# Attention heads normalised with tokens on partitions, and Wo a third of a tile later

**Trace summary.** How to read it: one execution, slowest core, us unless ns; L and a number is a source line. 1 busy time by engine, 2 the same in 40 slices (tenths; PEclk the granted TensorE clock), 3 DMA queues, 4 the chain that set the end, 5 groups by cost and what they waited for, 6 DMA issues and landing times.

```text
span 713.9 us, 12684 instructions
## 1 busy us (share of the span) xinstructions
PE 644.1 (90%) x4740; PEld 440.9 (62%) x4740; DVE 431.1 (60%) x1028; ACT 283.4 (40%) x431; POOL 129.6 (18%) x216
## 2 busy tenths in 40 slices
PE   3629999999997999989998698999999999999994
PEld 2324454554544444544444387888888888888884
DVE  0525757775648675785684536665656565656566
ACT  2005646564643554554567225222222222222221
POOL 2211226552122322521103110101010101010000
PEclk8557979997977897996899799999999999999998
DMA  6381342321413114121000000000000000000000
GB/s 138 55 222 31 62 104 34 74 64 28 75 32 45 31 33 75 19 36 24 3 2 2 1 1 0 2 16 1 11 6 2 15 1 16 1 16 1 16 1 29
DMA packets 44555, 23.65 MB, mean 33 GB/s; under 512 B 35792, under 2 KB 41040, under 8 KB 43600
## 3 DMA queue, kind: packets, MB, share of 16 engines
q1 hardware_dynamic: 44496, 22.85, 15.4%
HBM read 16.29 MB, written 6.29 MB: 32 GB/s over the span
## 4 chain that ended last, share of the span: by engine, by line
PE 75%; DVE 7%; issue 4%; SPq 4%; DMA 3%; POOL 3%; ACT 3%; ACTq 0%; DVEq 0%; POOLq 0%
PE pX L739 16%; PE pV L588 10%; PE pX L723 8%; PE pX L725 8%; PE pX L724 8%; PE pX L552 4%; PE pX L513 4%; DVE mp L947 3%; PE pM L626 2%; ACT probs L802 2%; PE pV L601 2%; PE pX L564 2%; PE pX L525 2%; PE pX L543 2%; PE pM L607 2%
## 5 line engine op out<-in xcount | busy, mean ns | idle before, releaser
L947 DVE TENSOR_REDUCE mp<-pX 128x4 f32<-128x1024 f32 (+4 forms) x128 | 149.8, 1186 | 115.1 <-PE pX L517 94.3
L802 ACT ACTIVATE probs<-pX 128x1024 f32<-128x1024 f32 x152 | 150.9, 1023 | 104.6 <-PE pX L543 73.6
L1032 DVE TENSOR_TENSOR probs<-probs,pX 128x512 f32<-128x512 f32 x128 | 87.3, 683 | 118.0 <-PE pX L725 114.8
L850 ACT ACTIVATE probs<-pX 128x512 f32<-128x512 f32 x128 | 76.5, 599 | 205.7 <-PE pX L725 205.7
L739 PEld LDWEIGHTS pX<-wd_sb,probs 128*128 128x128 f32 x1024 | 124.8, 192 | 5.4
L739 PE MATMUL pX<-wd_sb,probs 128*128 128x128 f32 x1024 | 125.0, 276 | 0.0
L588 PE MATMUL pV<-probs,vx 128*32 128x512 f32 (+1 forms) x736 | 96.3, 623 | 1.4 <-ACT probs L800 1.4
L552 PE MATMUL pX<-q,kx 50*128 50x512 f32 x248 | 64.9, 521 | 17.5 <-DMA q<-stage 12.2
L513 PE MATMUL pX<-kx,q 48*128 48x512 f32 (+4 forms) x256 | 66.7, 520 | 15.0 <-DMA q<-q_scr 12.1
L1041 DVE SCALAR_TENSOR_TENSOR z<-pX,wt,z 128x128 f32<-128x128 f32 x256 | 71.7, 342 | 1.4 <-PE pX L739 1.4
L723 PE MATMUL pX<-xh,gh 128*128 128x512 f32 x128 | 56.7, 443 | 2.6 <-DVE probs L1032 2.5
(11 more groups left out here) (119 smaller groups left out, 794.9 us busy)
## 6 DMA issues: line engine op xcount, KB each, us to landing
q<-q_scr SPq DMA_DIRECT2D x48, 128.0 KB, 4.7
xt<-xT SPq DMA_DIRECT2D x8, 512.0 KB, 4.9
q_scr<-qh SPq DMA_DIRECT2D x32, 64.0 KB, 2.2
q_scr<-ql SPq DMA_DIRECT2D x32, 64.0 KB, 2.2
q<-stage SPq DMA_DIRECT2D x128, 2.0 KB
out<-z SPq DMA_DIRECT2D x8, 256.0 KB, 2.3
wd_sb<-wd SPq DMA_DIRECT2D x1, 1024.0 KB, 13.2
raw<-wg SPq DMA_DIRECT2D x2, 512.0 KB, 5.6
```

Source lines behind the costliest of these rows:

```text
L802: act.activation(dst, src[:], ACT.Exp).then_inc(exp_done, 1)
L850: act.activation(sg[:, n % 2, :], pX[0][:, n % 2, :], ACT.Silu).then_inc(sg_done, 1)
L947: dve.tensor_reduce(mp[:, t % 2, 0, :, i, :], src[:, :, 0:2 * n].rearrange("p r (c v k) -> p r v c k", v=NV, k=32), AX.XY, ALU.max).then_i ...
L1032: dve.tensor_tensor(hid[:, n % 4, :], sg[:, n % 2, :], pX[1][:, n % 2, :], ALU.mult).then_inc(h_done, 1)
```

**Timings so far.**

| what | value |
|---|---|
| median of 2 runs | 708.28 us (703.41 to 713.15) |
| the profiled execution's own time | 715.72 us |
| span of the profiled execution | 713.9 us |
| TensorE (PE) busy | 644.1 us, 90% |
| VectorE (DVE) busy | 431.1 us, 60% |
| ScalarE (ACT) busy | 283.4 us, 40% |
| GpSimd (POOL) busy | 129.6 us, 18% |
| granted TensorE clock, whole run | 0.894 of full speed |

**Reference program.**

```python
attn = jax.nn.softmax(scores, axis=-1)
out = jnp.einsum('bskgw,bswkd->bskgd', attn, V_win)
out = out.reshape(B, S, HQ * HEAD_DIM)
return out @ Wo.T
...
x = _layernorm(x + _L0_attn_ref(x, L0_attn_Wq, L0_attn_Wk, L0_attn_Wv, L0_attn_Wo), axis=-1)
x = _layernorm(x + _L0_ffn_ref(x, L0_ffn_kernel_router_DE, L0_ffn_kernel_gating_EDF, L0_ffn_kernel_up_EDF, L0_ffn_kernel_down_EFD), axis=-1)
```

**Change tried.** The copy to po now orders its columns by group of heads. `sums` uses po, one group at a time, as the weights and 36 constant columns as the moving operand, so that tokens lie on partitions and each group has 32 features and 4 denominators. The reciprocal is taken of 16 columns, and the multiplication broadcasts each to 8 features. TensorE turns the result (`turn_heads`), ScalarE copies it to SBUF, and `output` (Wo) runs early in the next step. The residual addition and its statistics move with it, and the steps of the layer norm, the turning of normalised tiles, the router's logits and the routing are one step later; one more step runs beside the expert products.

```diff
-TAIL_END = NT + 9
+TAIL_END = NT + 10
...
-        rden = sb("rden", [P, P])
-        attT = sb("attT", [P, P])
+        rden = sb("rden", [P, G * KV])
+        att = sb("att", [P, P])
+        attT = sb("attT", [P, 2, P])
...
-        MOE_STEPS = {max(2 * i - 1, 0): NT + i for i in range(TAIL_END - NT)}
+        MOE_STEPS = {(i if i < 3 else 2 * i - 3): NT + i for i in range(TAIL_END - NT)}
...
             def sums(t):
                 pe.wait_ge(oT_done, t + 1)
-                for at, cols in ((0, C_ADD), (P, C_DREP)):
-                    for g in range(G):
-                        mm = pe.matmul(pV[32 * g:32 * g + 32, at:at + P], cst[:, cols:cols + 32],
-                                       po[:].rearrange("p (c g t) -> p c g t", c=4, g=G)[:, :, g, :], start=at == 0, stop=True, skip_group_check=True)
+                for g in range(G):
+                    mm = pe.matmul(pV[:, 36 * g:36 * g + 36], po[:, g * P:(g + 1) * P], cst[:, C_ADD:C_ADD + 36],
+                                   start=g == 0, stop=True, skip_group_check=True)
                 mm.then_inc(nd_psum, 1)
 
+            def turn_heads(t):
+                pe.wait_ge(att_done, t + 1)
+                pe.transpose(pM[:, 384:512], att[:], ident).then_inc(m_psum, 1)
+
             def output(t):
-                pe.wait_ge(att_done, t + 1)
-                pe.matmul(pM[:, 256:384], attT[:], wo_sb[:], start=True, stop=True,
-                          skip_group_check=True).then_inc(y_psum, 1)
+                return pe.matmul(pM[:, 256:384], attT[:, t % 2, :], wo_sb[:], start=True, stop=True,
+                                 skip_group_check=True)
...
-                if has(s + 1) or x_tile(s) is not None:
-                    wait(pe, z_done, min(s - 1, NT))
-                    at = SMALL["nm", s + 1] if has(s + 1) else SMALL["x1T", x_tile(s)]
-                    wait(pe, m_evac, at - 1)
+                if has(s + 1) or has(s - 2) or x_tile(s) is not None:
+                    wait(pe, m_evac, max((SMALL[key] for key in SMALL if STEP_OF[key] < s), default=0))
+                    wait(pe, z_done, min(s - 2, NT))
+                if has(s - 2):
+                    output(s - 2).then_inc(y_psum, 1)
...
                 if has(s - 1):
-                    wait(pe, m_evac, max((SMALL[key] for key in SMALL if STEP_OF[key] <= s), default=0))
-                    output(s - 1)
+                    wait(pe, z_done, s - 1)
+                    wait(pe, m_evac, SMALL["att", s - 1] - 1)
+                    turn_heads(s - 1)
...
-                    act.copy(po[:], pV[:]).then_inc(oT_done, 1)
+                    act.copy(po[:].rearrange("p (g c t) -> p c g t", g=G, c=4),
+                             pV[:].rearrange("p (c g t) -> p c g t", g=G, c=4)).then_inc(oT_done, 1)
...
+                if 0 <= s - 1 < NT:
+                    act.wait_ge(m_psum, SMALL["att", s - 1])
+                    wait(act, y_psum, s - 2)
+                    act.copy(attT[:, (s - 1) % 2, :], pM[:, 384:512]).then_inc(m_evac, 1)
                 exps(s, 4)
...
-                    dve.reciprocal(rden[:], pV[:, P:2 * P]).then_inc(den_done, 1)
+                    nd = pV[:, 0:4 * 36].rearrange("p (g e) -> p g e", g=G)
+                    dve.reciprocal(rden[:].rearrange("p (g v) -> p g v", g=G), nd[:, :, 32:36]).then_inc(den_done, 1)
...
-                    dve.tensor_tensor(attT[:], pV[:, 0:P], rden[:], ALU.mult).then_inc(att_done, 1)
+                    dve.tensor_tensor(att[:].rearrange("p (g v e) -> p g v e", g=G, v=KV),
+                                      nd[:, :, 0:32].rearrange("p g (v e) -> p g v e", v=KV),
+                                      rden[:].rearrange("p (g v o) -> p g v o", g=G, v=KV).broadcast_to([P, G, KV, HD]),
+                                      ALU.mult).then_inc(att_done, 1)
```

More of the change, by code:

```diff
@@ L44 @@
 C_ADD = C_REV + E
-C_DREP = C_ADD + 32
-C_SEL = C_DREP + 32
+C_DEN = C_ADD + 32
+C_SEL = C_DEN + KV
 C_VSEL = C_SEL + 2
@@ L124, in ln_group @@
 def ln_group(s):
-    m = (s - 5) // 4
-    return m if (s - 5) % 4 == 0 and 0 <= m < NGR else None
+    m = (s - 6) // 4
+    return m if (s - 6) % 4 == 0 and 0 <= m < NGR else None
 def x_tile(s):
-    t = s - 6
+    t = s - 7
     return t if 0 <= t < NT else None
 def lg_group(s):
-    m = (s - 10) // 4
-    return m if (s - 10) % 4 == 0 and 0 <= m < NGR else None
+    m = (s - 11) // 4
+    return m if (s - 11) % 4 == 0 and 0 <= m < NGR else None
 def rt_batch(s):
-    m = (s - 15) // 8
-    return m if (s - 15) % 8 in (0, 1) and 0 <= m < NT // RT_TILES else None
+    m = (s - 16) // 8
+    return m if (s - 16) % 8 in (0, 1) and 0 <= m < NT // RT_TILES else None
 def projected(s):
@@ L168 @@
         SMALL["lg", lg_group(s_)] = len(SMALL) + 1
+    if 0 <= s_ - 1 < NT:
+        SMALL["att", s_ - 1] = len(SMALL) + 1
     for key_ in SMALL:
@@ L683, in step @@
                 if lg_group(s) is not None:
+                    pe.wait_ge(z_done, min(s - 1, NT))
                     pe.wait_ge(m_evac, SMALL["lg", lg_group(s)] - 1)
@@ L829, in step @@
                     m = rt_batch(s)
-                    if (s - 15) % 8 == 0:
+                    if (s - 16) % 8 == 0:
                         act.wait_ge(rt_ops, m * RT_OPS + 2)
@@ L962, in negated, with residual, aggregate @@
                                   AX.X, ALU.max, negate=True).then_inc(nm_done, 1)
+            def residual(t):
+                if 0 <= t < NT:
+                    if t == 0:
+                        dve.wait_ge(s_z, 16)
+                    dve.wait_ge(y_psum, t + 1)
+                    read = max((SMALL[key] for key in (("nm", t + 3), ("x1T", t - 5)) if key in SMALL), default=0)
+                    wait(dve, m_evac, read)
+                    dve.tensor_tensor(tile(t), pM[:, 256:384], tile(t), ALU.add).then_inc(z_done, 1)
+                    if t >= 4:
+                        dve.wait_ge(mv_done, t - 3)
+                    dve.wait_ge(z_done, t + 1)
+                    dve.bn_stats(st6[:, t % 4, :], tile(t)).then_inc(st_done, 1)
+            def aggregate(t):
+                if 0 <= t < NT:
+                    dve.wait_ge(st_done, t + 1)
+                    dve.bn_aggr(mv[:, (t // 4) % 2, t % 4, :], st6[:, t % 4, :]).then_inc(mv_done, 1)
             def step(s):
                 t, a = s - 1, s + 2
-                m, half = rt_batch(s), (s - 15) % 8
+                m, half = rt_batch(s), (s - 16) % 8
                 largest_score(a, 0)
-                if 0 <= t - 1 < NT:
-                    dve.wait_ge(st_done, t)
-                    dve.bn_aggr(mv[:, ((t - 1) // 4) % 2, (t - 1) % 4, :], st6[:, (t - 1) % 4, :]).then_inc(mv_done, 1)
                 largest_score(a, 1)
+                residual(t - 1)
                 g = ln_group(s)
@@ L985, in step @@
                 largest_score(a, 2)
+                aggregate(t - 1)
                 if 0 <= t < NT:
@@ L988, in step @@
                     wait(dve, att_done, t)
-                    dve.reciprocal(rden[:], pV[:, P:2 * P]).then_inc(den_done, 1)
+                    nd = pV[:, 0:4 * 36].rearrange("p (g e) -> p g e", g=G)
+                    dve.reciprocal(rden[:].rearrange("p (g v) -> p g v", g=G), nd[:, :, 32:36]).then_inc(den_done, 1)
                     dve.wait_ge(den_done, t + 1)
-                    wait(dve, y_psum, t)
-                    dve.tensor_tensor(attT[:], pV[:, 0:P], rden[:], ALU.mult).then_inc(att_done, 1)
+                    wait(dve, m_psum, SMALL["att", t - 1] if t else 0)
+                    dve.tensor_tensor(att[:].rearrange("p (g v e) -> p g v e", g=G, v=KV),
+                                      nd[:, :, 0:32].rearrange("p g (v e) -> p g v e", v=KV),
+                                      rden[:].rearrange("p (g v o) -> p g v o", g=G, v=KV).broadcast_to([P, G, KV, HD]),
+                                      ALU.mult).then_inc(att_done, 1)
                 if m is not None and half == 1:
@@ L999, in step @@
                     negated(a)
[L1000 to L1004, removed]
-                if m is not None and half == 0:
[L1006 to L1014, removed]
+                if m is not None and half == 0:
+                    for n in range(2, 17):
                         rt_op(m, n)
@@ L1097, in constants @@
                     cst[base + HD * v + e, C_ADD + (2 * pr + v) * HD + e] = 1.0
-                    cst[base + 16 + v, C_DREP + (2 * pr + v) * HD + e] = 1.0
+                cst[base + 16 + v, C_DEN + 2 * pr + v] = 1.0
     for pr in range(NR):
```

**Forecast.** The prediction took TensorE to set the pace from 60 to 400 us. Its terms 16.6 + 5 - 10 + 1 gave 12.6 us, of which it took 11: 708 + 11 = 719 us, range 701 to 735.

**Outcome.** Run time went up by 6.2%.

The changed kernel takes 753.99 us (median of 11 runs, 749.15 to 761.46) against 710.54 us of the kernel before on the same chips: a ratio of 1.0616, 95% interval 1.0574 to 1.0658. It is slower by about 43 us. Ratios and percentages leave out executions that the chip disturbed, so they can differ a little from the quotient of the medians.

The account below looks back on a forecast made before the run.

Parts of the forecast that it names:

- TensorE sets the pace, so a microsecond added to it is mostly a microsecond of span.: From 60 to 400 us TensorE was taken as pacing, busy 57.72 of 60 us; VectorE savings count only where TensorE waited.
- VectorE gets some 23 us back, of which TensorE gains up to 10.: Reciprocal of 16 instead of 128 columns, on 32 tiles; TensorE's gain capped by its 10 us of waits on VectorE.
- The sums cost 0.5 us more a tile, the turning 0.3.: New TensorE work each tile: sums 16.6 us in all; turning the heads 10 us, about half hidden behind neighbouring products.
- Wo only moves to the next step.: Output product Wo, one step later: no cost entered; its residual addition was to find its product done.
- One more step beside the expert products costs 1 us.: At the end, one more step runs beside the first expert products, for an estimated 1 us.
- The clock.: Way to a faster result: closed TensorE gaps raise its clock from 0.89 to about 0.95, some 20 us, ending at 698.

**Why the prediction was wrong.**

The main cause of the 43 us is TensorE's clock, which the new products of 36 columns bring down. In the attention stage the granted clock fell from 0.87 to 0.80 on the mean, and the time at half clock between 60 and 450 us rose from 100.5 to 157 us (1.2 instead of 2.4 GHz). These 56.5 us are worth an estimated 22 us of the 35.8 us between the two profiled spans. The evidence is one size: with the same instructions, order and waits, but 128 columns moved by each of the four products instead of 36, the half-clock time is 27.5 us and the kernel takes 702.6 us, the time of the kernel before (ratio 0.9995, interval 0.9955 to 1.0034). The estimate comes from there: 50.0 us of span for 129.5 us of half-clock time, 0.39 us for each. The narrow products alone, put into the kernel before, made it 3.1% slower, with 140.5 us at half clock.

The other part, some 14 us, is not the clock. At full clock three tiles took 27.8 us before and 29.7 us in the changed kernel, with narrow or wide sums; with the old sums put back they took 29.4 us, so most of this belongs to the later order and the turning. With the old sums the changed kernel took 725.8 us, some 3% over before, at nearly the half-clock time of before (105.5 us).

The prediction was 719 us with a range of 701 to 735 us. Step by step:

- *TensorE sets the pace, so a microsecond added to it is mostly a microsecond of span.* This holds in part. In the order of before and at full clock, sums that are 0.4 us longer a tile brought three tiles from 27.8 to 28.6 us, 0.8 us for the 1.3 us added. In the new order, three tiles with sums of 1.16 us took 29.7 us and with sums of about 0.6 us 29.4 us: there almost nothing of it came through, so TensorE's busy time was not what set the pace.
- *VectorE gets some 23 us back, of which TensorE gains up to 10.* The first half is right (the reciprocal went from 948 to 226 ns, VectorE from 431.1 to 408.8 us). The second failed: TensorE's waits on VectorE were 10.0 us before and 10.6 us after. In the new order VectorE adds the residual and takes its statistics between the second and the third score maximum, ahead of reductions that free score banks for TensorE; that this ate the gain is read from the order of the code and was not tested alone.
- *The sums cost 0.5 us more a tile, the turning 0.3.* Right in size: by busy time the sums took 1.08 us instead of 0.68 and the turning 0.41. What the turning costs in the end was mis-sized: 5 us were forecast after hiding, and without it the changed kernel took 8 us (profiled spans) to 14 us (ratios) less.
- *Wo only moves to the next step.* This was priced at nothing, and it failed: with the later order alone and nothing else changed, the kernel before took 730.2 us against 709.0.
- *One more step beside the expert products costs 1 us.* Mis-sized: from the first expert product to the end it is 316.0 us (749.7 - 433.7) against 312.4, and with the later order alone 318.2.
- *The clock.* This is the step that failed most. It stood in the text only as a gain, a rise to 0.95 if TensorE's gaps closed; a loss was put at nothing. It went the other way. Busy time alone does not tell the clock: from 60 to 120 us TensorE was busy 57.99 us at a clock of 0.89 with the narrow sums and 56.76 us at 1.00 with the wide ones. The old sums were sixteen instructions of 128 columns into 32-column strips, four side by side, in 0.6 us; the new ones are eight instructions of 36 columns in 1.0 us. Of the 20 falls of the clock 16 came within 3 us behind them. The kernel before had shown that the clock can fall in this stage: it did so 12 times.

Without the clock the costs were forecast at 12.6 us in all and came to an estimated 14 us. That is luck: the gain of 10 us did not come, and the cost of the order was missing.

The Trainium skill, "TensorE: Matmul & The Clock Gate", section "Part 1: The HAM clock gate", says that the throttled state is the default and that activity releases it; the trace agrees, with 27.5 instead of 157 us at half clock once the same slots move more columns. Its section "HAM oscillation — how this bites in real kernels" lays the falls to gaps in which TensorE idles. The trace agrees in part: within the 4 us ahead of 12 of the 20 falls TensorE had paused for 0.6 us or more. But ahead of six it had not paused at all in those 4 us, and with the wide sums it stands idle longer between 60 and 380 us (23.8 us against 16.0) while the clock falls 4 times there against 16; here the measurement decides.

The order has a share of its own. With Wo in the next step and nothing else changed, the kernel took 730.2 us against 709.0 (ratio 1.031, interval 1.0204 to 1.0416): 29 us more at half clock, three tiles at full clock in 28.9 us instead of 27.8, and 5.8 us more in the expert stage, where TensorE waits 4.2 us for the last group's normalised tokens. Why the order lowers the clock stays open. TensorE pauses more in it (14 pauses of 0.6 us or more between 60 and 380 us against 5), and Wo's two products of 128 columns left their place between the score products and the weighted values, but no run isolates either. The shares of order, sums and turning (3.1%, 3.1% and about 2%) do not add up to the 6.2% of the whole, so a split of the 43 us into microseconds for each would be arbitrary.

**What to carry to other kernels.**

When a change adds small products to a TensorE that is always busy, count the columns that they move beside their duration: the granted clock in the windows shows what thin products do to all work that follows them. Whether the part of the array that they fill counts as well was not tested here. Before trading a few filled products for several thin ones, try the thin ones with a wider moving operand: here 128 columns cost 0.08 us a tile more than 36 and gave back about 50 us. And look for the clock in the profile of before: this kernel stood at 0.87 in its attention stage, and a change of its products took it to 0.80 in one form and to 0.96 in another. Then ask what a good clock hides: the wide form only equals the kernel before because its clock pays for longer steps.

**What the runs showed of the hardware.**

- The duration of these float32 products with 128x128 weights hardly depends on the columns they move: at full clock (60 to 94 us) eight took 4.3/4 = 1.08 us with 36 columns and 4.6/4 = 1.15 us with 128.
- More work on TensorE made the kernel faster: wider sums with useless columns brought it from 754 to 702.6 us, and the attention stage ended at 382.7 us instead of 433.7 us (start of the first expert product).
- The clock fell to half without a pause: ahead of six of the 20 falls of the changed kernel TensorE had been busy for 4 us on end.
- Taking a reciprocal of an eighth of the columns did not make it eight times shorter: 948 ns for 128 columns, 226 ns for 16.
